# Token stage of a one-layer tower: two products per sum on TensorE instead of three, loads held back, unread products and an earlier weight split

## The edit

The two imaginary products q3 and q4 are added on VectorE, so TensorE sums two products (256 matmul records in place of 384, at two per float32 product). The loads of weight groups 1 and 2 (eight of 768 KB), `before`, the bias, and what stands behind them in the queue, are issued once the last products of h are done. TensorE does 8 products that nobody reads between `arguments` and `tensor`, from the moment the coefficients are ready, and 16 between the two sets of transposes of the norm stage. VectorE's split of the fourth weight piece moves from behind the norm stage to ahead of the last copy of h, and GpSimd does its first splits in three parts each.

```diff
--- before.py
+++ after.py
@@ -53,6 +53,7 @@
 PAIRS = KC // 2
 LOADS = [("w", g, i) for g in range(KVH) for i in range(PAIRS)]
 AUX_PARTS = 4
+POOL_PARTS = 3
 FIRST_POOL = 3
 RING = 3 * PAIRS
 SLOT = 2 * GW
@@ -149,7 +150,7 @@
         ("coarse_turns", "fine_turns", "mags", "dec_done", "coarse_trig", "fine_trig"))
     link, coeffs, coarse_done, fine_re, fine_im, g_pool, g_re, g_im = (sem("t_" + n) for n in
         ("link", "coeffs", "coarse_done", "fine_re", "fine_im", "g_pool", "g_re", "g_im"))
-    h_done = sem("h_done")
+    h_done, q4_last = sem("h_done"), sem("t_q4_last")
     m.h_copied = [sem(f"h_copied{hh}") for hh in range(HH)]
 
     A = Region(m.work, m.work_words)
@@ -198,6 +199,9 @@
         sp.dma_start(outer[0:KT, 0:HJ * COARSE].bitcast(U16), io["outer"][:, 0:HJ * COARSE]).then_inc(outer_in, 16)
         sp.dma_start(cs.rearrange("p r j c -> p (r j c)"), io["x"]).then_inc(c_in, 16)
 
+    def summed(sp):
+        sp.wait_ge(h_done, CHUNKS)
+
     def powers(pool):
 
         pool.wait_ge(dec_done, 2)
@@ -239,20 +243,24 @@
             product(logs_of[1 + q][:], 0, 1 + q, logs)
             product(turns_of[q][:], 1, 1 + q, turns)
 
+    def unread(pe):
+
+        pe.wait_ge(coeffs, 1)
+        for _ in range(8):
+            nc.tensor.matmul(m.bank[0][:], m.identb[0:KT, :], outer[0:KT, 0:HALF], start=True, stop=True, skip_group_check=True)
+
     def tensor(pe):
         for q in range(CHUNKS):
             pe.wait_ge(g_re, q + 1)
-            pe.wait_ge(g_pool, q + 1)
-            if q == CHUNKS - 1:
-                pe.wait_ge(g_im, 1)
+            pe.wait_ge(g_im, q + 1)
             pe.wait_ge(fine_re, q + 1)
             pe.wait_ge(fine_im, q + 1)
             for jj in range(CHUNK):
                 j = q * CHUNK + jj
-                for i, (w, e) in enumerate(((gre[:, j], c2), (q3[q][:, jj], s2), (q4[q][:, jj], s2))):
+                for i, (w, e) in enumerate(((gre[:, j], c2), (q3[q][:, jj], s2))):
                     for hh in range(HH):
                         last = nc.tensor.matmul(pH[hh][q][:, jj].rearrange("p c a -> p (c a)"), e[own(hh), j, :],
-                                                w[own(hh)].rearrange("p c a -> p (c a)"), start=(i == 0), stop=(i == 2),
+                                                w[own(hh)].rearrange("p c a -> p (c a)"), start=(i == 0), stop=(i == 1),
                                                 skip_group_check=True)
             last.then_inc(h_done, 1)
 
@@ -326,7 +334,7 @@
             positive(dve, g_re, q)
             if q == CHUNKS - 1:
                 dve.wait_ge(fine_trig, 2)
-                v.tensor_tensor(q4[q], outer_of(1, q), inner(pre_psum, q), ALU.mult).then_inc(g_im, 1)
+                v.tensor_tensor(q4[q], outer_of(1, q), inner(pre_psum, q), ALU.mult).then_inc(q4_last, 1)
             v.tensor_tensor(q1, outer_of(0, q), inner(pre_psum, q), ALU.mult)
             if q < CHUNKS - 1:
                 dve.wait_ge(fine_turns, q + 2)
@@ -338,6 +346,10 @@
             dve.wait_ge(fine_trig, q + 1)
             dve.wait_ge(dec_done, q + 3)
             v.tensor_tensor(c2[:, chunk(q), :], cos_psum[q], d2[:, chunk(q), :], ALU.mult).then_inc(fine_re, 1)
+            dve.wait_ge(g_pool, q + 1)
+            if q == CHUNKS - 1:
+                dve.wait_ge(q4_last, 1)
+            v.tensor_tensor(f(q3[q]), f(q3[q]), f(q4[q]), ALU.add).then_inc(g_im, 1)
 
         dve.wait_ge(params_in, 16)
         after(done(v.tensor_scalar(u, u, 1 / (2 * PI), None, ALU.mult)))
@@ -393,7 +405,7 @@
             if q + 2 < CHUNKS:
                 fine(q + 2)
 
...
                 terms_copy=terms_copy, decays=decays,
                 trig_coarse=trig_coarse, trig_fine=trig_fine, copy=copy, copy_dve=copy_dve, vector=vector)
 
@@ -474,6 +486,11 @@
         for j in range(2):
             nc.scalar.activation(xn[:, 1, half(j)], m.ht[:, 1, half(j)], ACT.Identity, bias=shift[:], scale=rs[:, 1, :]).then_inc(xn_ready[1], 1)
 
+    def unread(pe):
+
+        for _ in range(16):
+            nc.tensor.matmul(m.bank[3][:, 0:2 * P], m.identb[:], m.ident[:].bitcast(BF16), start=True, stop=True, skip_group_check=True)
+
     def transposes(pe):
         for j in range(2):
             for t in range(TILES):
@@ -500,7 +517,7 @@
             nc.vector.tensor_tensor(columns(m.xl, t, j), features(t, j), columns(m.xh, t, j), ALU.subtract).then_inc(x_lo, 1)
 
     return dict(rows=rows, keep=keep, moments=moments, variances=variances, root=root,
...
                 high=high, low=low)
 
 
@@ -569,7 +586,7 @@
         last.then_inc(done, 1)
 
     def low_pool(pool, i):
-        low(pool, nc.gpsimd, ("w", 0, i), w_first)
+        low(pool, nc.gpsimd, ("w", 0, i), w_first, POOL_PARTS)
 
     def low_aux(pool, piece):
         low(pool, nc.gpsimd, piece, aux_ready, AUX_PARTS)
@@ -1266,10 +1283,11 @@
             sp.dma_start(m.rope[:].rearrange("p a b -> p (a b)"), io["rope"]).then_inc(m.consts_in, 16)
             sp.dma_start(m.masks[:].rearrange("p a b -> p (a b)"), io["masks"]).then_inc(m.consts_in, 16)
             sp.dma_start(m.cum[:], io["cum"]).then_inc(m.consts_in, 16)
+            tok["summed"](sp)
+            for piece in LOADS[PAIRS:3 * PAIRS]:
+                wts["load"](sp, piece)
             sp.dma_start(m.before[:].rearrange("p a b -> p (a b)"), io["before"]).then_inc(late_in, 16)
             sp.dma_start(m.bias[:], io["base_b"].rearrange("(a n) -> a n", a=1).broadcast_to([P, HID])).then_inc(late_in, 16)
-            for piece in LOADS[PAIRS:3 * PAIRS]:
-                wts["load"](sp, piece)
             wts["load"](sp, "ag")
             wts["load"](sp, "lb")
             for piece in LOADS[3 * PAIRS:4 * PAIRS]:
@@ -1305,9 +1323,11 @@
         @block.tensor
         def _(pe):
             tok["arguments"](pe)
+            tok["unread"](pe)
             tok["tensor"](pe)
             pe.wait_ge(m.ident_in, 16)
             norm["rows"](pe)
+            norm["unread"](pe)
             norm["transposes"](pe)
 
             def between(n, name):
@@ -1375,6 +1395,7 @@
             nc.vector.memset(m.halfpi[:], PI / 2)
             nc.vector.memset(m.eps[:], EPS).then_inc(small, 1)
             tok["vector"](dve)
+            wts["low_first"](dve, 3)
             tok["copy_dve"](dve, CHUNKS - 1, 1)
             for i in range(4):
                 for t in range(TILES):
@@ -1383,7 +1404,6 @@
             norm["normalise"](dve)
             for j in range(2):
                 norm["low"](dve, j)
-            wts["low_first"](dve, 3)
 
             def between(n, name):
                 if (n, name) in lows:
```

More of the change, by code:

```diff
@@ L394, in vector @@
                 fine(q + 2)
-    return dict(multipliers=multipliers, sync=sync, powers=powers, factors=factors, arguments=arguments, tensor=tensor, decay_one=decay_one,
+    return dict(multipliers=multipliers, sync=sync, summed=summed, powers=powers, factors=factors, arguments=arguments, tensor=tensor, unread=unread, decay_one=decay_one,
                 terms_copy=terms_copy, decays=decays,
@@ L502, in norm_stage @@
     return dict(rows=rows, keep=keep, moments=moments, variances=variances, root=root,
-                normalise=normalise, normalise_act=normalise_act, transposes=transposes,
+                normalise=normalise, normalise_act=normalise_act, unread=unread, transposes=transposes,
                 high=high, low=low)
```

## The computation

```python
def tok(A_abslog, A_phase, C, L):            # C = x: (32, 64, 64, 2)
    A = jnp.exp(A_abslog + 1j * A_phase)     # (64, 64)
    dtA = jnp.log(A)
    Cc = (C[..., 0] + 1j * C[..., 1]) * (A - 1.0) / dtA
    K = jnp.exp(dtA[:, :, None] * t)         # t = 0..1023
    return 2.0 * jnp.einsum('chn,hnl->chl', Cc, K).real
h = tok(...)                                 # (32, 64, 1024)
h = h + attn(layernorm(h), Wq, Wk, Wv, Wo)   # 32 heads, 8 key/value heads, width 128
h = h + ffn(layernorm(h), gate_w, base_w, base_b, lora_A, lora_B)
```

## Baseline

| what | value |
|---|---|
| time, median of 3 runs (range) | 336.46 us (335.71 to 336.77) |
| profiled execution: its time, its span | 336.52 us, 335.0 us |
| spans of the eight cores | 331.3 to 335.0 us |
| busy: PE, DVE, ACT, POOL | 303.3, 249.0, 155.1, 67.3 us |
| chain that ended last: PE, DVE, issue, ACT | 83%, 6%, 5%, 3% |

### Its profile

How to read it: one execution, slowest core, us unless ns; L and a number is a source line. 1 busy time by engine, 2 the same in 40 slices (tenths; PEclk the granted TensorE clock), 3 DMA queues, 4 the chain that set the end, 5 groups by cost and what they waited for, 6 DMA issues and landing times.

```text
span 335.0 us, 6003 instructions; the slowest of 8 cores (331.3 to 335.0 us)
## 1 busy us (share of the span) xinstructions
PE 303.3 (91%) x2169; PEld 176.1 (53%) x2169; DVE 249.0 (74%) x449; ACT 155.1 (46%) x558; POOL 67.3 (20%) x59
## 2 busy tenths in 40 slices
PE   1377658999999999999999999999899999999995
PEld 0177556466475475565655664754454444445542
DVE  4993077879989979979979889865634999648241
ACT  6944162547547565765675676575622000011100
POOL 0599260000321223024110000321330000000220
PEclk9998779999999999999999999999999999999999
DMA  6999900039996074092191380560646991000003
GB/s 148 303 327 305 330 36 2 0 89 287 346 303 234 2 194 183 0 269 112 34 300 45 106 271 2 157 223 0 189 189 206 290 314 70 0 1 2 0 2 125
DMA packets 10621, 50.21 MB, mean 150 GB/s; under 512 B 1696, under 2 KB 2432, under 8 KB 8544
## 3 DMA queue, kind: packets, MB, share of 16 engines
q1 hardware_dynamic: 10336, 49.42, 46.3%
q10 hardware_dynamic: 256, 0.40, 0.6%
HBM read 48.77 MB, written 1.05 MB: 149 GB/s over the span
## 4 chain that ended last, share of the span: by engine, by line
PE 83%; DVE 6%; issue 5%; ACT 3%; POOL 1%; DMA 1%; DVEq 0%; POOLq 0%
PE bank L1049 17%; PE bank L713 12%; PE bank L714 12%; PE bank L715 12%; PE bank L254 5%; PE bank L810 3%; PE bank L793 3%; PE bank L1086 2%; PE bank L1085 2%; PE bank L1084 2%; PE bank L751 2%; PE bank L749 2%; PE bank L791 2%; DVE group L568 1%; PE bank L776 1%
## 5 line engine op out<-in xcount | busy, mean ns | idle before, releaser
L713 PE MATMUL bank<-group,x_high 128*128 128x256 bf16 (+1 forms) x256 | 85.0, 332 | 1.1 <-issue 1.0
L714 PE MATMUL bank<-group,x_high 128*128 128x256 f16 (+1 forms) x256 | 84.8, 331 | 0.0
L715 PE MATMUL bank<-group,x_low 128*128 128x256 bf16 (+1 forms) x256 | 84.7, 331 | 0.0
L568 DVE TENSOR_TENSOR group<-group 128x1536 f16<-128x1536 f32 (+1 forms) x37 | 68.4, 1890 | 0.0
L628 POOL TENSOR_TENSOR base_parts<-base_parts 128x512 f16<-128x512 f32 x16 | 22.0, 1400 | 97.0 <-DVE work L971 57.6
L713 PEld LDWEIGHTS bank<-group,x_high 128*128 128x128 f16 x256 | 24.5, 96 | 23.6 <-issue 8.8
L715 PEld LDWEIGHTS bank<-group,x_low 128*128 128x128 f16 x256 | 24.5, 96 | 18.9
L1049 PE MATMUL bank<-group,oT 128*128 128x512 bf16 (+1 forms) x144 | 33.2, 387 | 0.0
L714 PEld LDWEIGHTS bank<-group,x_high 128*128 128x128 f16 x256 | 24.6, 96 | 15.1
L828 ACT ACTIVATE work<-bank,work 128x128 f32<-128x128 f32 x64 | 22.6, 373 | 11.3 <-issue 10.4
L1049 PE MATMUL bank<-base_parts,oT 128*128 128x512 bf16 x112 | 26.6, 388 | 0.0
(11 more groups left out here) (189 smaller groups left out, 544.4 us busy)
## 6 DMA issues: line engine op xcount, KB each, us to landing
group<-in_wqkv SPq DMA_DIRECT2D x32, 768.0 KB, 11.9
group<-in_wo SPq DMA_DIRECT2D x9, 1024.0 KB, 9.9
base_parts<-in_wo SPq DMA_DIRECT2D x7, 1024.0 KB, 15.8
group<-in_base SPq DMA_DIRECT2D x8, 512.0 KB, 5.9
out_rows<-h_rows SPq DMA_DIRECT2D x4, 256.0 KB, 2.6
ag<-in_ag SPq DMA_DIRECT2D x1, 544.0 KB, 25.6
bias<-in_base_b SPq DMA_DIRECT2D x1, 512.0 KB, 11.7
lb<-in_lb SPq DMA_DIRECT2D x1, 512.0 KB, 26.1
```

The lines of the kernel that those rows point to most:

```text
L568: last = engine.tensor_tensor(rest, part, high, ALU.subtract)
L713: mm(out, xh[:, c, tok], wv[0], start=(c == 0), stop=False, skip_group_check=True)
L714: mm(out, xh[:, c, tok], wv[1], start=False, stop=False, skip_group_check=True)
L715: last = mm(out, xl[:, c, tok], wv[0], start=False, stop=(c == KC - 1), skip_group_check=True)
```

## On the chip

The kernel now needs 1.6% less time.

| what | before | after |
|---|---|---|
| time, median | 336.23 us (335.71 to 336.77) | 330.64 us (330.45 to 331.25) |
| ratio, 95% interval | | 0.9837 [0.9818, 0.9855] |
| profiled execution: time, span | 336.52, 335.0 us | 330.80, 329.2 us |
| spans of the eight cores | 331.3 to 335.0 us | 327.8 to 329.2 us |

The account below looks back on a forecast made before the run. The prediction took TensorE as the limit, its pauses caused by loads delaying its instructions. Savings of 6.0 + 1.4 + 1.0 - 0.5 = 7.9 us took 336.46 to 328.6 us, range 325.8 to 332.2.

Parts of the forecast that it names:

- The pauses are the loads' doing: TensorE's two unexplained stretches, 2.14 and 2.38 us, before the last copy of h: waiting for its own instructions behind the loads.
- Four additions of 0.65 us, VectorE done at 31.1 us: VectorE, fully busy making the factors: four additions of 0.65 us each move its end from 28.5 to 31.1 us.
- Products done at 33.2 to 34.6 us, 6.0 us saved: TensorE's products of h: end at 33.2 to 34.6 us instead of 39.96, saving 5.4 to 6.8, 6.0 taken.
- the slow of the two paces that were foreseen: A chunk's 64 records on TensorE: about 3.5 us at half the clock, against 2.1 us at the fast pace.
- 1.4 us for the transposes back: Norm stage: unread products bring the full clock to the 16 transposes back (3.36 us at 0.58), saving 1.4 us.
- 1.0 us for the early split: Projections: their 1.00 us pause until VectorE's split of the fourth piece goes when that split is made early.
- 0.5 us given back for loads during the norm stage: Norm stage: loads now running there could make instructions late again, a loss of 0.5 us.
- The way to the other side: Held-back groups arrive late or stall engines in norm stage and first steps: 338.5 us; chance of slower 0.04.

## Review

### Why the prediction was right in direction and missed in size

**The main cause.** The kernel got 5.6 us faster (336.23 to 330.64), inside the forecast range of 325.8 to 332.2. More than half of it came because the products of h ended earlier: the last copy of h starts at 36.92 us instead of 39.96 on the slowest cores. The norm stage gave another 1.3 us and the projections 1.2. TensorE no longer pauses among its products for instructions that come late behind the loads. What set the end in its place is VectorE with its four additions, and that is why it was 5.6 us and not 9.6. With the split of the fourth weight piece at its old place in both, two products took 332.20 us and three products without additions 327.06: moving the sum to VectorE cost 5.1 us net. The rest of the change but for the early split (loads held, unread products, GpSimd in parts) was worth 9.6 us by itself, 336.65 to 327.06, and 8.1 of them go when the loads are issued early again (335.19 us). In the changed kernel the same loads issued early cost nothing measurable (330.96 us). There TensorE waits before each chunk for factors, 1.59 us before the last. That a late instruction hides in such a wait is argued from this and not shown by itself: on core 0 of that kernel the packets of the instruction queue start at 28.7 us, in the chunk ahead of that wait, and at 36.9, after the products. So holding the loads and shortening the product list both end the pauses, and the second has a price.

**The pauses are the loads' doing, said the prediction.** Right, where TensorE has no slack: with three products and the loads early there are pauses of 1.3 to 3.7 us on all eight cores, beside loads at some 250 to 360 GB/s on core 0, and with the loads held none. That it is the instructions that are late rests on where the instruction queue's packets stand, beside the pauses. The Trainium skill ("Runtime: NRT & Kernel Launch", section "Instruction fetch mechanics") says that each sequencer fetches its instructions through its own DMA queue in 16 KiB blocks, and that crossing a block is mostly hidden. The trace shows the blocks of 16,384 bytes. Hidden the crossings were with the loads held, and with loads in flight only in the kernel in which TensorE waits for VectorE.

**Four additions of 0.65 us, VectorE done at 31.1 us.** This is the step that failed. They took 1.29, 0.93, 1.12 and 1.32 us, 4.66 in all instead of 2.6, and the last factors were ready at 33.6. The 0.65 us came from operations that read PSUM for one operand. The addition has all operands in SBUF, and so have GpSimd's. With one operand in PSUM the same addition took 0.68 us; with GpSimd's pieces whole the last one took 2.82 us in place of 1.40. It waits for the GpSimd instruction at hand. The Trainium skill ("SBUF — State Buffer", section "SBUF: two separate sides") calls the port pair that the two engines share "an exclusive lock, not a bandwidth split", taken by a VectorE operation with two SBUF inputs against a GpSimd one that reads SBUF. These runs agree: 0.68 us against 2.82 and 1.40, by where the operands lie and how long GpSimd's instructions are.

**No term for GpSimd's splits in three parts.** The prediction gave them nothing. With the changed kernel's three pieces whole again, 3 us each, the last addition and the early split waited for whole pieces and the kernel took 334.66 us. Some of these 4.0 us is a granted clock of 0.81 on cores 0 to 3; cores 4 to 7, without it, ended 3 to 4 us later too. Without the three parts most of the gain is gone.

**Products done at 33.2 to 34.6 us, 6.0 us saved.** They ended at 36.92, so 3.0 were saved. Beside the late factors, the last chunk's 64 records took 3.25 us, near the slow of the two paces that were foreseen (3.5 us): the granted clock was 0.50 to 0.51 from 34.2 to 37 us.

**1.4 us for the transposes back.** They did fall from 3.36 to 1.97 us, with a granted clock of 1.00 instead of 0.58, but the projections then waited 1.02 us for the low halves of x, so that about 0.5 us was left (0.12 us stood there before). Without the unread products the kernel took 331.30 us, which is not clearly more. They may have bought nothing.

**1.0 us for the early split.** The pause went as forecast: from the start of the projections to the first transposes of the attention the chain is 1.24 us shorter. With the split put back the pause was 0.83 to 0.86 us on every core and the kernel took 332.20 us. What the early split is worth as a whole is less sure. Cores 0 to 3 of that run had a granted clock of 0.81 in the projections, and cores 4 to 7, at 1.00, were only 0.4 us longer in the mean than in the changed kernel. It also has a price and a risk that the prediction did not see. The split has both operands in SBUF beside GpSimd, and stands ahead of a copy that TensorE waits for. On cores 1 and 2 of the changed kernel it held that copy up by 0.6 us. With three products and no additions it took 2.7 us on seven cores and 9.59 us on one, and that one core set the time (333.37 us).

**0.5 us given back for loads during the norm stage.** Nothing of the sort. The normalisation was 0.85 us quicker: GpSimd's splits of two other weights ran beside it before (VectorE's two scalings took 1.67 us, now 1.00) and come later now. The other cores of the kernel before bear it out: with GpSimd's splits already running the scalings took 1.67 to 1.72 us on four cores, and 1.00 on the two where GpSimd began over 1 us after them.

The sum on the slowest cores: 3.04 (products) + 0.85 (normalisation) + 1.39 - 0.90 (transposes, less the wait) + 1.24 (projections) = 5.62 us. The chain reaches the four transposes of the first query heads at 70.36 us before and at 64.74 after, 5.62 apart, and at the end the spans are 5.8 us apart: next to nothing behind them gave or took. That the total came this near the forecast owes something to luck. The products gave 3.0 us less than was taken for them and the transposes 0.9 less; 0.85 from the normalisation, the 0.5 that was not lost and 0.24 more in the projections made up for 1.6 of these 3.9.

**The way to the other side**, late weights and stalls in the first steps, did not show.

### What to carry to other kernels

Price an operation by a row with its operands in the same memories and with the same neighbours running, not by one of the same shape: an addition of 0.68 us was 1.40 beside short GpSimd instructions and 2.82 beside long ones. Before shortening TensorE's list, ask whether it was long or only interrupted; with three products, holding back loads nobody needs yet gave 8.1 us here, while adding the two imaginary products on VectorE, to save TensorE the third, cost 5.1. Where VectorE and GpSimd must both work in SBUF, cut GpSimd's work in short instructions and keep VectorE's away from the operations that others wait for.

### What the runs showed of the hardware that was not expected

- A VectorE instruction can lose its turn many times over. One of 2 us alone took 9.59 us on one core of eight and 7.19 us on all cores of another kernel, until GpSimd's nine instructions were done; on the other seven cores of the first, where it started within 0.4 us of the same moment, it took 2.7 us.
- GpSimd's and VectorE's busy times include this waiting: nine parts took 9.03 us where GpSimd went first, 10.76 us where VectorE's split got its turn, and 11.6 us in the changed kernel, where the last addition and the split ran beside them.
- The recorded granted clock does not tell the whole pace. The changed kernel's first chunk, 64 records, took 3.6 to 3.7 us on all eight cores, with the unread products just ahead of it; on the slowest core the clock is recorded as 1.00 there. The second chunk took 3.50 us on the slowest core and 2.08 on cores 1 and 4, and 1.00 is recorded on all three. Without the unread products the first chunk took 3.3 to 3.7 us, on core 0 at a recorded 1.00 and on core 4 at 0.50 for most of it. What sets this pace stays open.
- The clock of one die can dip alone. In four kernels run side by side on one chip (the split put back, with two and with three products; GpSimd's pieces whole; the addition from PSUM) cores 0 to 3 show a granted clock of 0.81 for 5 to 8 us of the projections, with TensorE busy throughout, and cores 4 to 7 stay at 1.00. The changed kernel shows 1.00 on all eight cores there. Whether the chip or the kernels made the difference, no run here tells.
